# A four-layer graph attention kernel: the DMA queue's list is laid out anew, and three 512 KB transfers move apart

## The chip, the cores and the metric

The kernel runs on one core of one Trainium2 chip. The metric is the device time of one execution in microseconds (us), the median of several runs. Five engines work at once: TensorE (PE) multiplies matrices, VectorE (DVE), ScalarE (ACT) and GpSimd (POOL) do the elementwise work, and SyncE (SP) issues nearly all DMA transfers. Each engine runs its own list of instructions in order, and waits at a semaphore where it needs another engine's result.

## The reference

32 graphs of 512 nodes, each with 256 features per node, pass through four graph-attention layers that share one 512x512 adjacency matrix. After each layer the input is added and the sum is normalised.

```
x = layernorm(x + L0(x, adj))   # MLP, attention without mask (512 wide), MLP, attention with mask (256 wide)
x = layernorm(x + L1(x, adj))   # 8 heads, mask and prior
x = layernorm(x + L2(x, adj))   # 4 heads, mask
x = layernorm(x + L3(x, adj))   # 4 heads, mask

h = x @ W                                        # per head
e[i, j] = leaky_relu(f1[i] + f2[j], 0.2)         # f1 = h . a_src, f2 = h . a_dst
att = softmax(where(adj > 0, e, -9e15), axis=j)
out = elu(att @ h)
```

The kernel counts the attentions as layers 0 to 4: 0 and 1 are the two of L0 (wide, one head), 2 is L1 (8 heads), 3 is L2 and 4 is L3 (4 heads each).

## The kernel before

One graph is a round of work. A hardware loop runs over the graphs, software-pipelined: in one iteration the engines work at layer 0 for graph i, at layers 1 and 2 and the start of layer 3 for graph i-1, at the rest of layer 3 and at layer 4 for graph i-2, and store the result of graph i-3. Three iterations ahead of the loop and three behind it are written out, 28 run in the loop.

The order of the work on each engine is written out by hand in the table `SCHEDULE` (from L33), one list per engine. A word is a step, the numbers behind it are layer, head and tile, and each `~` ahead of it means one graph further back. `whole_iteration` (L428) walks the list. Nothing moves an instruction but this table: if a step has to wait, all that stands behind it in the same list waits too.

The steps of this case:

- `fw.l` (SP, L548): layer l's score rows f1, which ACT's step `rows.l` has put into SBUF, are written to a small DRAM buffer. It waits for `rows.l`.
- `f1.l.h` (SP, L560): the row of head h is read back from that buffer, spread over 128 partitions: a transfer of 256 KB into one of three buffers `f1_rows`. It waits for `fw.l` to have landed and for the buffer's last user to be done. The buffers go round in the order of the f1 steps in SP's list (`ring`, with `F1_RING = 3`), so the order also settles which row takes which buffer.
- `load_x`, `load_res` (SP, L526 and L535): the graph's input, 512 KB, once for layer 0 (`x_in`) and once for the residual after layer 1 (`xB`). `store_y` (L542): the result, 512 KB, after layer 4's normalisation `norm.4`.
- `step.l.h` (ACT, L1049): four activations of 128x512 make the comparison matrix of a head from its row. It waits for `f1.l.h`. `T.l.h` and `N.l.h` (DVE, L840 and L846) apply the mask; `heads` and `heads_n` (PE) multiply with the values.
- `score.0.1` and `score.1.1` (DVE, L703) read the single rows f1.0.0 and f1.1.0 of the wide layers, and `exps.0` and `exps.1` (ACT) work on what they leave.
- `rest1.3.0` and `rest1.3.1` (DVE, L834) prepare the values of layer 3; `rest1.3.1` stands behind `T.3.0` in DVE's list, and the first product of layer 3 on PE waits for it.

Around the turn of the loop ACT's list reads `... h.3.3 rows.3 | h.1.0 h.1.1 exps.3 h.1.2 h.1.3 step.3.0 step.3.1 rows.1 step.3.2 step.3.3 exps.1`, where the bar is the turn. In the middle of an iteration it reads `step.4.2 exps.2 h.0.1 h.0.2 h.0.3 rows.0 step.4.3 step.2.0 step.2.1 step.2.2 exps.0 step.2.3`. DVE's list reads there `T.4.3 ... rows.0.1 T.2.0 ... T.2.1 score.0.1 T.2.2 wide_weights.0.0`.

Of the kernel before, what the change touches and what calls it, by code (L numbers as in the profile page):

```python
# [31 lines left out]

SCHEDULE = {  # L33
    "sync": """
        load_x ~load_res ~~~store_y ~~f1.3.0 ~~f1.3.1 ~~f1.3.2 ~~f1.3.3 ~fw.1 ~f1.1.0 ~~fw.4 ~~f1.4.0 ~~f1.4.1
        ~~f1.4.2 ~fw.2 ~~f1.4.3 ~f1.2.0 fw.0 ~f1.2.1 ~f1.2.2 f1.0.0 ~f1.2.3 ~f1.2.4 ~f1.2.5 ~f1.2.6 ~f1.2.7
        ~fw.3""",
    "tensor": """
        ~~score.3 ~h.1.2 ~h.1.3 ~rows.1 ~~heads.3.0.0 ~~heads.3.1.0 ~score.1 ~~heads_n.3.0.0 ~~heads.3.2.0
        ~~heads_n.3.0.1 ~~heads_n.3.1.0 ~~heads_n.3.1.1 ~~heads.3.0.1 ~~heads.3.1.1 ~~heads_n.3.2.0  # L40
# [1245 lines left out]
```

## Time and profile before

| | before |
|---|---|
| time, median of 3 runs (lowest to highest) | 4594.74 us (4589.58 to 4597.59) |
| the profiled execution's own time | 4596.06 us |
| its span, first to last instruction | 4594.3 us |
| busy: PE, DVE, ACT, POOL | 88%, 81%, 57%, 20% |
| mean granted TensorE clock | 0.945 |
| moved by DMA | 217.07 MB, mean 47 GB/s |
| one round of the loop | 139.05 us, 28 of them between 479.7 and 4373.1 us |

All 28 rounds of the loop take the same time, so one of them, at 2146 to 2285 us of the span, can stand for the rest. Times in the rows below are microseconds from the start of the span. "Idle before" is how long an engine stood still ahead of an instruction, and the arrow names what ended that.

### The profile page before, as it was taken

To read this page: it belongs to the slowest core of one execution; us is meant where nothing else is said; L and a number is where in the kernel's file an instruction comes from. 1 tells how busy PE (TensorE), PEld (TensorE's weight loads), DVE (VectorE), ACT (ScalarE), POOL (GpSimd) and SP (SyncE) were. 2 spreads that over 40 slices of the span, in tenths; PEclk is the share of its full clock that TensorE was granted. 3 is DMA by queue.
4 is the path that set the end of the run, shared out by engine and by line. 5 is a ranking of instruction groups with operands and counts; after the bars stand their busy time and mean duration, and the time that the engine had idled before them with its cause. 6 is when DMAs were issued, how large, how long until landed. Compare 5 with 4: busy or idle time off the path is not lost.

```text
span 4594.3 us, 125942 instructions
## 1 busy us (share of the span) xinstructions
PE 4023.2 (88%) x48676; PEld 3115.3 (68%) x48676; DVE 3712.4 (81%) x7308; ACT 2595.9 (57%) x4935; POOL 927.6 (20%) x620
## 2 busy tenths in 40 slices
PE   6898888898888898888898888998888988888964
PEld 4677766677666677666677666777666776666763
DVE  5688878788878798788797788887787888787876
ACT  2556555656555656555565555565556565555552
POOL 0122211212212222212222112222112122122221
PEclk8999999999999999999999999999999999999987
DMA  2111111111111111111111111111111011111110
GB/s 71 43 32 56 56 39 46 57 32 57 52 41 48 55 34 57 48 43 50 52 36 57 43 41 57 42 47 55 41 46 57 32 57 50 43 48 55 34 50 29
DMA packets 145205, 217.07 MB, mean 47 GB/s; under 512 B 17824, under 2 KB 68768, under 8 KB 144608
## 3 DMA queue, kind: packets, MB, share of 16 engines
q1 hardware_dynamic: 143808, 208.58, 14.3%
q8 instruction: 439, 7.19, 0.6%
q14 instruction: 158, 1.29, 0.1%
q10 hardware_dynamic: 800, 0.00, 0.0%
HBM read 190.58 MB, written 17.96 MB: 45 GB/s over the span
## 4 chain that ended last, share of the span: by engine, by line
PE 49%; DVE 21%; issue 11%; DMA 8%; ACT 7%; SPq 2%; DVEq 1%; POOL 0%; ACTq 0%; POOLq 0%
PE bank L1122 27%; PE bank L1203 14%; DMA f_rows<-f_dram 7%; DVE tm L844 5%; ACT tm L1056 4%; PE bank L1114 3%; PE bank L1248 3%; DVE nm L850 3%; DVE regionB L830 2%; DVE zbA L741 2%; PE bank L1231 2%; DVE regionC L837 1%; DVE regionA L732 1%; ACT rows L1008 1%; DVE qB L876 1%
## 5 line engine op out<-in xcount | busy, mean ns | idle before, releaser
L1056 ACT ACTIVATE tm<-f_rows,steep 128x512 bf16<-128x512 f32 x2048 | 1288.1, 709 | 189.4 <-DMA f_rows<-f_dram 135.8
L1203 PE MATMUL bank<-regionC,tm 128*128 128x65 bf16 x12288 | 490.5, 203 | 280.3 <-DVE regionC L837 253.2
L1203 PEld LDWEIGHTS bank<-regionC,tm 128*128 128x128 bf16 x12288 | 459.6, 103 | 295.6 <-issue 288.6
L597 POOL TENSOR_TENSOR regionC<-regionC 128x520 bf16<-128x520 f32 x256 | 391.0, 1547 | 1073.1 <-DVE regionC L837 1073.1
L591 POOL TENSOR_TENSOR rstd<-ve,minus_half 128x4 f32<-128x4 f32 x128 | 141.2, 1103 | 2051.2 <-DVE ve L809 2051.2
L844 DVE TENSOR_TENSOR tm<-tm,maskT 128x2048 bf16<-128x2048 bf16 x256 | 353.5, 1381 | 183.7 <-ACT tm L1056 181.3
L1203 PE MATMUL bank<-regionC,nm 128*128 128x65 bf16 x12288 | 461.4, 196 | 45.3 <-DVE nm L850 45.3
L1122 PE MATMUL bank<-wx,regionA 128*128 128x256 f32 (+1 forms) x2048 | 464.5, 382 | 5.6 <-DVE wx L632 5.6
L1203 PEld LDWEIGHTS bank<-regionC,nm 128*128 128x128 bf16 x12288 | 426.2, 99 | 56.2 <-issue 28.8
L1122 PE MATMUL bank<-regionA 128*128 128x512 f32 x1024 | 461.1, 598 | 0.0
L1203 PEld LDWEIGHTS bank<-regionB,tm 128*128 128x128 bf16 x12288 | 400.7, 97 | 59.4 <-issue 49.8
L1122 PEld LDWEIGHTS bank<-wx,regionA 128*128 128x128 f32 x2048 | 383.9, 190 | 61.7 <-DVE wx L632 6.4
L1203 PE MATMUL bank<-regionB,tm 128*128 128x66 bf16 x12288 | 412.1, 193 | 12.7 <-DVE tm L844 12.7
L844 DVE TENSOR_TENSOR tm<-tm,priorT 128x2048 bf16<-128x2048 bf16 x256 | 353.0, 1379 | 3.3 <-ACT tm L1056 3.3
L1042 ACT ACTIVATE vhC<-hpC 128x512 f32<-128x512 f32 x128 | 79.7, 623 | 455.5 <-DVE hpC L896 455.5
L1122 PEld LDWEIGHTS bank<-regionA 128*128 128x128 f32 x1024 | 190.2, 191 | 216.6 <-issue 216.6
L850 DVE TENSOR_TENSOR nm<-maskT,tm 128x2048 bf16<-128x2048 bf16 x256 | 313.9, 1226 | 1.0
L597 POOL TENSOR_TENSOR regionB<-regionB 128x528 bf16<-128x528 f32 x128 | 236.7, 1868 | 206.3 <-DVE regionB L837 206.3
L1122 PE MATMUL bank<-wx,xTC 128*128 128x264 f32 x1024 | 250.2, 398 | 15.9 <-ACT xTC L958 15.9
L1122 PE MATMUL bank<-hB,regionB 128*128 128x259 f32 x1024 | 239.6, 385 | 3.1 <-DVE regionB L737 3.1
L680 DVE TENSOR_REDUCE mx<-rows 2x1 f32<-2x512 f32 (+2 forms) x160 | 107.8, 674 | 160.8 <-ACT rows L1008 159.8
L1122 PEld LDWEIGHTS bank<-wx,xTC 128*128 128x128 f32 x1024 | 186.4, 192 | 68.8 <-ACT xTC L958 38.7
(152 smaller groups left out, 6968.2 us busy)
## 6 DMA issues: line engine op xcount, KB each, us to landing
f_rows<-f_dram SPq DMA_DIRECT2D x576, 256.0 KB, 3.3
x_in<-in_x_dram SPq DMA_DIRECT2D x32, 512.0 KB, 4.0
xB<-in_x_dram SPq DMA_DIRECT2D x32, 512.0 KB, 5.7
out_dram<-tC SPq DMA_DIRECT2D x32, 512.0 KB, 7.2
w<-in_L_gnn_mlp_w_dram SPq DMA_DIRECT2D x2, 512.0 KB, 7.7
regionC<-in_adj_dram SPq DMA_DIRECT2D x1, 1024.0 KB, 8.2
wx<-in_L_gnn_W_fc_dram SPq DMA_DIRECT2D x1, 1024.0 KB, 9.6
f_dram<-rows SPq DMA_DIRECT2D x64, 2.0 KB
```

The costliest lines, as they stand in the source:

```text
L591: gp.tensor_tensor(ly.rstd[:, :], ly.ve[:, :], minus_half[:, :], ALU.pow).then_inc(ly.rstd_ready.sem, 1)
L597: gp.tensor_tensor(flat(x2, t), flat(x1, t), upper(x1, t), ALU.subtract).then_inc(L[l].rest2_ready.sem, 1)
L680: ins = dve.tensor_reduce(ly.mx[0:2 * H, :], fr[l], AX.X, ALU.max)
L741: dve.reciprocal(A.rden[:, :], bank(("den",))[:, :]).then_inc(rden_ready.sem, 1)
L830: dve.tensor_tensor(x0[:, two, :, a, 0:F], h, x0[:, two, :, a, F:F + 1].broadcast_to([P, 2, H, F]), ALU.mult).then_inc(ly.product_ready.se ...
L844: dve.tensor_tensor(x, x, mask, ALU.min).then_inc(L[l].T_ready.sem, 1)
L850: dve.tensor_tensor(nm[nm_slot[job]][:, :, :].rearrange("p t n -> p (t n)"), maskT[:, :, :].rearrange("p t n -> p (t n)"), tm[tm_slot["T", ...
L1056: act.activation(tm[tm_slot[job]][:, t, :], f1_rows[f1_slot["f1", l, h]][:, :], ACT.Relu, scale=STEEP, bias=L[l].steep[:, t, h:h + 1]).the ...
L1114: last = pe.transpose(out[:, n * P:(n + 1) * P], src[:, t, k * P:(k + 1) * P], ident[:, :])
L1122: last = pe.matmul(out[:, 0:n], lhsT(k), rhs(k), start=(k == 0), stop=(k == K - 1))
L1203: last = pe.matmul(out[:, t * n:(t + 1) * n], w[:, j, t * P:(t + 1) * P], x, start=(t == 0 and j == 0 and part == 0), stop=(t == NT - 1 an ...
L1248: last = pe.matmul(out[:, n * D:(n + 1) * D], Bs.xT[:, k, t * P:(t + 1) * P], woT[:, k, :], start=(k == 0), stop=(k == KD - 1))
```

## The change

Only SP's list differs. The lists of the four other engines are word for word the same, and so are all functions. One line is removed from the file, so a line number behind the table is one lower after the change.

```diff
     "sync": """
-        load_x ~load_res ~~~store_y ~~f1.3.0 ~~f1.3.1 ~~f1.3.2 ~~f1.3.3 ~fw.1 ~f1.1.0 ~~fw.4 ~~f1.4.0 ~~f1.4.1
-        ~~f1.4.2 ~fw.2 ~~f1.4.3 ~f1.2.0 fw.0 ~f1.2.1 ~f1.2.2 f1.0.0 ~f1.2.3 ~f1.2.4 ~f1.2.5 ~f1.2.6 ~f1.2.7
-        ~fw.3""",
+        ~~f1.3.2 load_x ~fw.1 ~~f1.3.3 ~f1.1.0 ~~~store_y ~~fw.4 ~~f1.4.0 ~~f1.4.1 ~~f1.4.2 ~fw.2 ~f1.2.0 fw.0
+        ~f1.2.1 ~~f1.4.3 ~f1.2.2 ~f1.2.3 f1.0.0 ~f1.2.4 ~f1.2.5 ~f1.2.6 ~f1.2.7 load_res ~fw.3 ~f1.3.0 ~f1.3.1""",
```

A step with one `~` less at the end of the list is the same step as one with one `~` more at the start of the next iteration. So `load_res` now stands ahead of `fw.3`, f1.3.0 and f1.3.1 stand right behind it and ahead of the turn of the loop, `load_x` stands behind f1.3.2, and `store_y` behind f1.1.0. Besides that `fw.1` stands ahead of f1.3.3, f1.4.3 has moved behind `fw.0` and f1.2.1, and f1.0.0 behind f1.2.3.

First place: SP at the turn of the loop. Before, these rows follow the turn; `f1_dram3` is layer 3's buffer in DRAM, `t_ready2_` the residual of layer 2, `norm_steps4_` the normalisation of layer 4.

```order
L532 ISA [waits product_done_xT_0]
L532 DMA x_in<-in_x_dram 128x4x256
L537 REGISTER_ALU
L539 ISA [waits t_ready2_]
L539 DMA xB<-in_x_dram 128x4x256
L543 ISA
L545 ISA [waits norm_steps4_]
L545 DMA out_0_dram<-tC 128x4x256
L406 ISA
L565 ISA [waits step_ready2_]
L566 DMA f1_rows0<-f1_dram3 128x512 [waits f1_written3_]
```

After the change the rows of layer 3 come ahead of the turn, behind the write of that buffer.

```order
L536 ISA
L538 DMA xB<-in_x_dram 128x4x256 [waits t_ready2_]
L557 DMA f1_dram3<-rows 4x512 [waits step_ready3_,rows_out3_]
L405 REGISTER_ALU
L565 DMA f1_rows1<-f1_dram3 128x512 [waits step_ready2_,f1_written3_]
L405 REGISTER_ALU
L565 DMA f1_rows2<-f1_dram3 128x512 [waits step_ready2_,f1_written3_]
```

Between the write of `f1_dram3` and its first reading back no large transfer is left.

Second place: SP right behind the first place, up to layer 1's row; `rows_out1_` is ACT's step `rows.1`, `step_ready3_` the steps of layer 3. Before:

```order
L566 DMA f1_rows2<-f1_dram3 128x512 [waits step_ready2_,f1_written3_]
L406 REGISTER_ALU
L566 DMA f1_rows0<-f1_dram3 128x512 [waits step_ready3_,f1_written3_]
L552 ISA
L558 DMA f1_dram1<-rows 1x512 [waits col_steps1_,rows_out1_]
L406 REGISTER_ALU
L565 REGISTER_ALU [waits step_ready3_]
L566 DMA f1_rows1<-f1_dram1 128x512 [waits f1_written1_]
```

After:

```order
L531 DMA x_in<-in_x_dram 128x4x256
L551 ISA
L557 DMA f1_dram1<-rows 1x512 [waits col_steps1_,rows_out1_]
L405 REGISTER_ALU
L565 DMA f1_rows1<-f1_dram3 128x512 [waits step_ready3_,f1_written3_]
L405 REGISTER_ALU
L564 REGISTER_ALU [waits step_ready3_]
L565 DMA f1_rows2<-f1_dram1 128x512 [waits f1_written1_]
L542 ISA
L544 ISA [waits norm_steps4_]
L544 DMA out_0_dram<-tC 128x4x256
```

The fourth row of layer 3 now stands behind the write of layer 1's row, which waits for `rows.1`; the store has come to stand behind both.

Third place: SP in the middle of an iteration, from layer 4's last row (`f1_dram4`) or layer 2's first (`f1_dram2`) to layer 0's row (`f1_dram0`). Before:

```order
L566 DMA f1_rows2<-f1_dram4 128x512 [waits step_ready4_,f1_written4_]
L566 DMA f1_rows0<-f1_dram2 128x512 [waits step_ready4_,f1_written2_]
L552 ISA
L558 DMA f1_dram0<-rows 1x512 [waits col_steps0_,rows_out0_]
L406 ISA
L565 REGISTER_ALU [waits step_ready4_]
L566 DMA f1_rows1<-f1_dram2 128x512 [waits f1_written2_]
L406 REGISTER_ALU
L566 DMA f1_rows2<-f1_dram2 128x512 [waits step_ready4_,f1_written2_]
L406 ISA
L565 REGISTER_ALU [waits step_ready2_]
L566 DMA f1_rows0<-f1_dram0 128x512 [waits f1_written0_]
```

After:

```order
L565 DMA f1_rows0<-f1_dram2 128x512 [waits step_ready4_,f1_written2_]
L557 DMA f1_dram0<-rows 1x512 [waits col_steps0_,rows_out0_]
L565 DMA f1_rows1<-f1_dram2 128x512 [waits step_ready4_,f1_written2_]
L565 DMA f1_rows2<-f1_dram4 128x512 [waits step_ready4_,f1_written4_]
L405 REGISTER_ALU
L565 DMA f1_rows0<-f1_dram2 128x512 [waits step_ready2_,f1_written2_]
L405 ISA
L564 ISA [waits step_ready2_]
L565 DMA f1_rows1<-f1_dram2 128x512 [waits f1_written2_]
L405 REGISTER_ALU
L564 REGISTER_ALU [waits step_ready4_]
L565 DMA f1_rows2<-f1_dram0 128x512 [waits f1_written0_]
```

Layer 4's last row now stands behind the write that waits for `rows.0`, and layer 0's row stands behind layer 2's fourth, which waits for the buffer that `step.2.1` frees.

## Rows read from the trace of the kernel before

**Rows 1.** The page: the chain that ended last, its shares by line.

```profile
PE bank L1122 27%; PE bank L1203 14%; DMA f_rows<-f_dram 7%; DVE tm L844 5%; ACT tm L1056 4%; PE bank L1114 3%; PE bank L1248 3%; DVE nm L850 3%; DVE regionB L830 2%; DVE zbA L741 2%; PE bank L1231 2%; DVE regionC L837 1%; DVE regionA L732 1%; ACT rows L1008 1%; DVE qB L876 1%
```

**Rows 2.** The chain in order of time: start, length, what; turn of the loop.

```profile
2149.85 7.56 DMA f_rows<-f_dram
```

**Rows 3.** SP's timeline, turn of the loop: start, length, what, count.

```profile
2145.74 0.26 SPq L558 DMA_DIRECT2D f_dram<-rows  x1
...
2148.15 0.40 SPq L545 DMA_DIRECT2D out_dram<-tC  x1
2148.82 10.35 SPq L566 DMA_DIRECT2D f_rows<-f_dram  x4
```

**Rows 4.** ACT's timeline: h.1.3, then step.3.0 with step.3.1.

```profile
2151.42 0.39 ACT L958 ACTIVATE hB<-bank 128x258 f32<-128x258 f32 x1 [0.48 <-PE bank L1122]
2156.21 5.01 ACT L1056 ACTIVATE tm<-f_rows,steep 128x512 bf16<-128x512 f32 x8 [4.41 <-DMA f_rows<-f_dram]
```

**Rows 5.** Waits of ACT (total us, times, longest): loop; then one round's start, first, eighth, last.

```profile
ACT tm L1056 <- DMA f_rows<-f_dram: 117.6, 56, 5.2
...
ACT tm L1056 <- DMA f_rows<-f_dram: 5.2, 1, 5.2
...
ACT tm L1056 <- DMA f_rows<-f_dram: 2.1, 1, 2.1
...
ACT tm L1056 <- DMA f_rows<-f_dram: 2.7, 1, 2.7
```

**Rows 6.** PE's timeline: first products of layer 3, and later ones.

```profile
2161.32 3.68 PE L1203 MATMUL bank<-regionC,tm 128*128 128x65 bf16 x64 [8.87 <-DVE regionC L837]
...
2167.54 2.17 PE L1203 MATMUL bank<-regionC,nm 128*128 128x65 bf16 x64
...
2170.52 1.18 PE L1203 MATMUL bank<-regionC,nm 128*128 128x65 bf16 x32
```

**Rows 7.** SP's timeline: fw.1; fw.4 with its rows; the rows behind fw.0.

```profile
2161.85 0.24 SPq L558 DMA_DIRECT2D f_dram<-rows  x1
...
2198.95 0.26 SPq L558 DMA_DIRECT2D f_dram<-rows  x1
2200.35 1.33 SPq L566 DMA_DIRECT2D f_rows<-f_dram  x3
...
2219.85 21.09 SPq L566 DMA_DIRECT2D f_rows<-f_dram  x8
```

**Rows 8.** Issue to landing of single rows: f1.4.0, f1.4.1, f1.2.1.

```profile
DMA to landing us min/median/max: 3.4/3.4/3.4
...
DMA to landing us min/median/max: 3.6/3.6/3.6
...
DMA to landing us min/median/max: 3.1/3.1/3.1
```

**Rows 9.** DVE's timeline: T.3.3, and the first reader of the store's end.

```profile
2167.58 1.21 DVE L844 TENSOR_TENSOR tm<-tm,maskT 128x2048 bf16<-128x2048 bf16 x1
...
2182.04 0.68 DVE L916 SCALAR_TENSOR_TENSOR tC<-hpC,xC 128x512 f32<-128x512 f32 x1
```

**Rows 10.** ACT's timeline: step.4.3 with step.2.0 to step.2.2, then exps.0.

```profile
2219.22 10.04 ACT L1056 ACTIVATE tm<-f_rows,steep 128x512 bf16<-128x512 f32 x16
2234.06 0.21 ACT L1024 ACTIVATE u<-u 128x4 f32<-128x4 f32 x1 [4.80 <-DVE u L698]
```

**Rows 11.** DVE's timeline: T.4.3, and score.0.1, which reads f1.0.0.

```profile
2226.56 1.49 DVE L844 TENSOR_TENSOR tm<-tm,maskT 128x2048 bf16<-128x2048 bf16 x1
...
2233.94 0.48 DVE L703 TENSOR_SCALAR zbA<-f_rows,M 128x512 f32<-128x512 f32 x1
```

**Rows 12.** Windows: stretch, length, PE, PEld, DVE, ACT, POOL, PEclk, DMA, GB/s.

```profile
2154.00:2155.00 1.00, 0.00 (x0) 0.00 (x0) 0.00 (x0) 0.00 (x0) 1.00 (x2) 0.89 1.01 386
2164.00:2165.00 1.00, 1.00 (x20) 0.91 (x17) 1.00 (x3) 1.00 (x3) 1.00 (x1) 0.50 0.49 170
```

**Rows 13.** ACT's timeline: step.3.0 in the first iteration behind the loop.

```profile
4381.35 5.01 ACT L1056 ACTIVATE tm<-f_rows,steep 128x512 bf16<-128x512 f32 x8 [4.55 <-DMA f_rows<-f_dram]
```

## The prediction

> **What bounds the kernel now.** I read the page's chain first. It is shared among TensorE, VectorE and others, but its third item is no computation: the row transfers f_rows<-f_dram hold 7% of the span [rows 1]. Going along the chain in order of time shows where: at the turn of the loop the chain leaves the engines, passes through SP's list and sits 7.56 us in one such transfer [rows 2]. SP's own timeline says why it is so long. The write of layer 3's rows (fw.3) goes out at 2145.74; then x_in, xB and the store go out, the last at 2148.15, and f1.3.0 only at 2148.82, behind 1.5 MB on the same queue [rows 3]. ACT has finished h.1.3 at 2151.81 and stands until 2156.21, 4.41 us, for that row [rows 4]. DVE's T.3.0 waits for ACT, rest1.3.1 stands behind T.3.0, and PE stands 8.87 us before the first product of layer 3 [rows 6]. At this place every engine waits for this one row, so a shorter wait shortens the round.
>
> ACT's waits, read for the first 20 us of each of the 28 rounds of the loop, are 5.2 us in the first, 2.1 us in the eighth, the shortest, 2.7 us in the last, and 96.4 us in all 28, a mean of 3.44 us; the rest of the loop's 117.6 us, 21.2 us, is a short wait for f1.4.0 [rows 5].
>
> **The change part by part.** No transfer is added or taken away, and the lists of the other engines stay, so all of it is in when each transfer is issued.
>
> *The row f1.3.0 (a gain).* It now stands right behind fw.3. A row needs the write of its layer to have landed: from fw.4 to f1.4.0 that takes 2200.35 - 2198.95 = 1.40 us [rows 7], with the same four rows. f1.3.0 would go out at 2145.74 + 1.40 = 2147.14 and, with the 3.4 us that f1.4.0 takes [rows 8], land at 2150.54. ACT is ready at 2151.81, so step.3.0 waits for h.1.3 and no longer for the row, and the whole wait goes: 3.44 us a round. f1.3.1 and f1.3.2 follow within about 1.5 us and are needed 2.5 and 5.6 us after step.3.0's start; covered. Bounds: 2.1 us, the shortest wait [rows 5]; and no more than 2156.21 - 2150.54 = 5.67 us can go, if all else at the turn came earlier too. I take the mean.
>
> *The row f1.3.3 (a loss).* It now stands behind fw.1, which waits for rows.1 on ACT. Before, fw.1 went out 2161.85 - 2156.21 = 5.64 us after step.3.0's start [rows 4, 7]; with step.3.0 at 2151.85 that is 2157.49. f1.3.3 goes out some 0.4 us later (an estimate: one issue of 0.24 us and a register instruction) and lands 3.4 us on, at 2161.3. step.3.3 could have begun 2.5 us after step.3.2 at 2157.5, that is at 2160.0: ACT waits 1.3 us, and step.3.3 ends at 2163.8. DVE would want T.3.3 at 2167.58 - 4.36 = 2163.22 [rows 9] and is late by 0.6 us; queued behind it are score.1.1 and N.3.2, for which the PE products at 2170.52 [rows 6] had next to no room. I take 0.4 us, between nothing and 1.3 us.
>
> *The rows f1.4.3 and f1.0.0 (a loss).* f1.2.1 goes out behind fw.0 as before, at 2219.85 [rows 7]. f1.4.3 had gone out some 10 us earlier; it now follows 0.5 us behind (three issues take 1.33 us [rows 7]) and as second of a run lands in 3.6 us [rows 8]: at 2223.95. ACT wanted it for step.4.3 at 2219.22 [rows 10] and waits 4.7 us. Behind step.4.3 stand step.2.0 to step.2.2, exps.0 and step.2.3. That wait is nearly covered: ACT had stood 4.80 us before exps.0 [rows 10], and DVE asks for step.4.3's result (four activations of 10.04 / 16 = 0.63 us, done at 2226.46) at 2226.56 [rows 11]. But f1.0.0 now stands behind f1.2.3, which needs the buffer of step.2.1. Twelve activations from 2223.95 put step.2.1's end at 2231.48; f1.2.3 goes out 0.15 us later, f1.0.0 0.5 us after that, at 2232.13, and lands 3.4 to 3.6 us on, at 2235.5 to 2235.7. DVE read it for score.0.1 at 2233.94 [rows 11], with DVE busy before and after: it now waits 1.6 to 1.8 us, and T.2.2, the wide weights, exps.0 and step.2.3 move by as much. I take 1.7 us. Bounds: nothing, if DVE has room behind it, and 4.7 us, if the whole of ACT's wait gets through.
>
> *The large transfers.* Their own moves I cost at nothing. load_res waits for layer 2's residual, from which fw.3's rows are computed later, so it cannot hold fw.3 up. load_x's data is wanted in the next iteration's layer 0 only; it goes out after all three early rows. store_y goes out behind f1.1.0, at about 2159, and its end is first asked for at 2182.04 [rows 9], with room for three landings of the present kind.
>
> The Trainium skill speaks against this arithmetic in one point: DMA: Bandwidth & Descriptors, section Latency and other measured facts, puts the HBM's access latency at 0.2 us on average and 2 us under high load. By that rule a row beside a 512 KB transfer could land up to some 2 us later than the rows I took, an estimate from that page; the trace has rows of a run of three at 3.4 and 3.6 us [rows 8], which shows no such step, but under light traffic. It bears on the third rival.
>
> *Sum.* A round of the loop: -3.44 + 0.4 + 1.7 = -1.34 us; times 28 is -37.5 us. The iteration ahead of the loop has the same steps: -1.3 us. The first behind it has ACT's wait of 4.55 us [rows 13] and no layer 0: -4.55 + 0.4 = -4.1 us. Together -43 us. The profiled execution took 4596.06 us (its span is 4594.3 us), so 4553 us; it lies 1.3 us above the median of the runs, which changes nothing here.
>
> **Rivals.**
>
> 1. *The clock stays up.* PE's last product before the pause ended at 2161.32 - 8.87 = 2152.45; in 2154 to 2155 the granted clock falls (0.89), and in 2164 to 2165, with PE at work again, it is still 0.50, the 1.2 GHz level [rows 12]. 64 products take 3.68 us there and 2.17 us at the full level [rows 6]. If the pause, 8.87 - 4.36 = 4.5 us, becomes too short for the fall, another 1.5 us a round go, 42 us: 4511 us. Against it: the clock fell about 2.4 us into the pause, before the new one would end. TensorE: Matmul & The Clock Gate, section Why this matters for your kernels, in the Trainium skill says that a wait for DMA inside a loop drops the clock, and a shorter pause is its advice; whether this one is short enough no row shows.
>
> 2. *The late rows are hidden.* If DVE's wait for f1.0.0 is made up behind it (VectorE instructions stretched to 1.49 us [rows 11] that run at 1.21 us elsewhere [rows 9] may shrink when they start later), the 1.7 us fall away: -43 - 29 * 1.7 = -92, 4504 us.
>
> 3. *The rows in mid-round cost more than the turn gives (slower).* A chain of two landings, f1.4.3 and f1.0.0, sets when score.0.1 runs, and each microsecond that they land later is one of the round. The break-even is 1.34 us for both together. At 4.6 us each, 2.0 us in all later than taken, the round is 0.66 us longer: 28 * 0.66 + 0.66 - 4.1 = +15, 4611 us. For it: a row behind large transfers takes over 7 us [rows 2]. Against it: no large transfer is near those two rows.
>
> 4. *Gain and loss cancel.* If the turn gives only the smallest wait of the loop, 2.1 us, because ACT and PE are next in line at the turn, -2.1 + 0.4 + 1.7 = 0 remains: with the ends about 4592 us.
>
> **How the numbers follow.** Forecast 50%, around 4535 to 4572 us by the bounds of f1.3.3 and half a microsecond either way on the 1.7. Rival 1 14%, rival 2 12%, rival 3 11%, rival 4 13%. A measurement can tell about 0.2% (9.2 us) from no change: faster means below 4585.5 us, slower above 4603.9 us. Faster gets the forecast and rivals 1 and 2 with a little of rival 4, 78%; slower rival 3, 10%; the same the rest, 12%. The range reaches from rival 2 to rival 4: 4502 to 4592 us.
>
> **What would show it.** Right: ACT's wait for f_rows at the turn is gone or under 0.5 us and the row lands 3 to 4 us after its issue; ACT waits 1 to 1.5 us before step.3.3 and 4 to 5 us before step.4.3; DVE waits 1.5 to 2 us for f_rows before L702 (L703 before); a round takes 137.7 us. Wrong: PE still stands over 7 us before layer 3's products, or DVE waits before T.4.3, or a round takes 139 us or more.

## The result, and the profile after

The changed kernel takes 4560.83 us (4553.67 to 4564.72, 4 runs), the kernel before beside it 4595.23 us (4589.58 to 4597.59). The ratio is 0.9925, 95% interval [0.9908, 0.9942]: 34.4 us faster, where 43 were forecast. The time lies inside the stated range.

The page of the changed kernel, chain by line, against [rows 1]: the row transfers have gone from 7% to 6% of a shorter span, and TensorE's matmuls at L1121 have gone up from 27% to 34%.

```profile
PE bank L1121 34%; PE bank L1202 10%; ACT tm L1055 8%; DMA f_rows<-f_dram 6%; DVE tm L843 3%; PE bank L1247 2%; PE bank L1113 2%; DVE zbA L740 2%; PE bank L1230 2%; PE bank L1158 1%; ACT rows L1007 1%; DVE regionC L836 1%; PE bank L1165 1%; ACT xTC L957 1%; DVE qB L875 1%
```

The waits of the whole kernel (total us, times, longest) show a wait that has moved more than it has gone. ACT now waits longer for rows in all than before (251.1 us; it was 135.8 us) in a kernel that is faster; PE waits less at layer 3 (162.4 us; it was 253.2 us), and DVE waits for f1.0.0 once a round, which before it did in no round of the loop. Before:

```profile
PE bank L1203 <- DVE regionC L837: 253.2, 32, 9.7
...
ACT tm L1056 <- DMA f_rows<-f_dram: 135.8, 64, 5.2
```

After:

```profile
ACT tm L1055 <- DMA f_rows<-f_dram: 251.1, 130, 5.7
...
PE bank L1202 <- DVE regionC L836: 162.4, 32, 8.9
...
DVE zbA L702 <- DMA f_rows<-f_dram: 41.4, 32, 2.7
```

SP's timeline of the changed kernel in one round, against [rows 3, 7]: load_res, then fw.3, three rows 1.47 us behind it, load_x behind those, fw.1, two rows, the store.

```profile
2123.13 0.39 SPq L538 DMA_DIRECT2D xB<-in_x_dram  x1
2135.19 0.26 SPq L557 DMA_DIRECT2D f_dram<-rows  x1
2136.66 1.77 SPq L565 DMA_DIRECT2D f_rows<-f_dram  x3
2138.76 0.39 SPq L531 DMA_DIRECT2D x_in<-in_x_dram  x1
2146.75 0.24 SPq L557 DMA_DIRECT2D f_dram<-rows  x1
2147.18 1.04 SPq L565 DMA_DIRECT2D f_rows<-f_dram  x2
2148.56 0.40 SPq L544 DMA_DIRECT2D out_dram<-tC  x1
```

ACT's timeline in the same round, against [rows 4, 10]: step.3.0 follows h.1.3 with no wait; step.3.3 waits 1.94 us for f1.3.3; step.4.3 waits 4.31 us for f1.4.3, and step.2.2 0.95 us.

```profile
2140.84 0.39 ACT L957 ACTIVATE hB<-bank 128x258 f32<-128x258 f32 x1 [0.48 <-PE bank L1121]
2141.12 4.99 ACT L1055 ACTIVATE tm<-f_rows,steep 128x512 bf16<-128x512 f32 x8
...
2151.26 2.56 ACT L1055 ACTIVATE tm<-f_rows,steep 128x512 bf16<-128x512 f32 x4 [1.94 <-DMA f_rows<-f_dram]
...
2209.92 7.47 ACT L1055 ACTIVATE tm<-f_rows,steep 128x512 bf16<-128x512 f32 x12 [4.31 <-DMA f_rows<-f_dram]
2218.34 2.56 ACT L1055 ACTIVATE tm<-f_rows,steep 128x512 bf16<-128x512 f32 x4 [0.95 <-DMA f_rows<-f_dram]
```

DVE's timeline in the same round: T.3.0 and rest1.3.1 at the turn, then T.3.3 [rows 9], then T.4.3 without a wait and score.0.1 with one of 1.22 us [rows 11].

```profile
2143.70 1.64 DVE L843 TENSOR_TENSOR tm<-tm,maskT 128x2048 bf16<-128x2048 bf16 x1 [0.57 <-ACT tm L1055]
2145.27 2.08 DVE L836 TENSOR_TENSOR regionC<-regionC 128x1040 f32<-128x1040 f32 x1
...
2153.85 1.23 DVE L843 TENSOR_TENSOR tm<-tm,maskT 128x2048 bf16<-128x2048 bf16 x1 [0.18 <-ACT tm L1055]
...
2212.72 1.49 DVE L843 TENSOR_TENSOR tm<-tm,maskT 128x2048 bf16<-128x2048 bf16 x1
...
2221.41 0.49 DVE L702 TENSOR_SCALAR zbA<-f_rows,M 128x512 f32<-128x512 f32 x1 [1.22 <-DMA f_rows<-f_dram]
```

PE's first products of layer 3 in that round, against [rows 6]: the pause is 5.62 us and no longer 8.87, and the 64 products still take 3.68 us.

```profile
2147.50 3.68 PE L1202 MATMUL bank<-regionC,tm 128*128 128x65 bf16 x64 [5.62 <-DVE regionC L836]
```

One round shows the places, but the rounds are not all alike, though it says above that they take the same time: before the change they take 137.3 to 140.3 us, so the sizes are read over all 28. The table gives, for the profiled execution of each kernel, how long after fw.3's start in SP's timeline the named instruction starts, as the mean over the loop's rounds (28; for "middle only" 27), and the round from one fw.3 to the next. The kernels on the right are those of the experiments. Each column is one execution, and executions of one kernel differ by up to 13 us, that is by up to 0.5 us a round; the one of "GpSimd later" is the longest of its five, 10.7 us above their median.

| us after fw.3 | before | changed | turn only | middle only | f1.4.3 back | GpSimd later | large behind | rest1 first |
|---|---|---|---|---|---|---|---|---|
| step.3.0, ACT | 10.38 | 6.72 | 6.93 | 10.33 | 6.79 | 7.01 | 7.08 | 6.65 |
| first product of layer 3, PE | 15.49 | 12.48 | 12.45 | 15.44 | 12.55 | 12.11 | 12.49 | 11.53 |
| transpose of x_in, PE | 29.92 | 27.20 | 26.94 | 29.83 | 27.20 | 28.21 | 26.95 | 27.16 |
| fw.0, SP | 73.55 | 70.94 | 70.50 | 73.52 | 71.10 | 71.87 | 70.60 | 70.70 |
| score.0.1's reading of f1.0.0, DVE | 88.06 | 86.88 | 85.13 | 89.50 | 85.63 | 87.77 | 85.18 | 85.23 |
| round | 139.07 | 137.87 | 136.19 | 140.49 | 136.61 | 138.75 | 136.19 | 136.23 |

Read down the second column against the first: 3.66 us are won at step.3.0, 3.01 are left at the first product, 2.72 at the transpose of x_in, 2.61 at fw.0, and 1.18 behind score.0.1. The round is 1.20 us shorter; 28 rounds make 33.6 us.

### The profile page after: what moved, and what is told of

Its sections match the earlier page's. It is cut to its first block, busy times and chain, and to the rows that moved or that the text cites. A ratio compares the mean times of both kernels' runs of the same rounds, so it can differ in the third digit from the quotient of the medians.

```text
span 4560.1 us, 125886 instructions
## 1 busy us (share of the span) xinstructions
PE 4035.2 (88%) x48676; PEld 3118.7 (68%) x48676; DVE 3733.0 (82%) x7308; ACT 2593.7 (57%) x4935; POOL 930.1 (20%) x620
## 4 chain that ended last, share of the span: by engine, by line
PE 54%; ACT 11%; DVE 10%; issue 8%; DMA 6%; SPq 1%; DVEq 1%; ACTq 0%; POOL 0%; POOLq 0%
PE bank L1121 34%; PE bank L1202 10%; ACT tm L1055 8%; DMA f_rows<-f_dram 6%; DVE tm L843 3%; PE bank L1247 2%; PE bank L1113 2%; DVE zbA L740 2%; PE bank L1230 2%; PE bank L1158 1%; ACT rows L1007 1%; DVE regionC L836 1%; PE bank L1165 1%; ACT xTC L957 1%; DVE qB L875 1%
## 5 line engine op out<-in xcount | busy, mean ns | idle before, releaser
L1055 ACT ACTIVATE tm<-f_rows,steep 128x512 bf16<-128x512 f32 x2048 | 1291.9, 710 | 286.5 <-DMA f_rows<-f_dram 251.1
L1202 PE MATMUL bank<-regionC,tm 128*128 128x65 bf16 x12288 | 492.0, 203 | 191.3 <-DVE regionC L836 162.4
L1121 PE MATMUL bank<-wx,regionA 128*128 128x256 f32 (+1 forms) x2048 | 464.5, 382 | 7.3 <-DVE wx L631 7.3
L1121 PE MATMUL bank<-regionA 128*128 128x512 f32 x1024 | 461.1, 598 | 0.0
L843 DVE TENSOR_TENSOR tm<-tm,maskT 128x2048 bf16<-128x2048 bf16 x256 | 365.8, 1429 | 84.8 <-ACT tm L1055 83.9
L1121 PEld LDWEIGHTS bank<-wx,regionA 128*128 128x128 f32 x2048 | 383.9, 190 | 63.4 <-DVE wx L631 8.1
L1121 PEld LDWEIGHTS bank<-regionA 128*128 128x128 f32 x1024 | 190.2, 191 | 216.6 <-issue 216.6
L1121 PE MATMUL bank<-wx,xTC 128*128 128x264 f32 x1024 | 250.7, 399 | 15.9 <-ACT xTC L957 15.9
L1121 PE MATMUL bank<-hB,regionB 128*128 128x259 f32 x1024 | 240.6, 386 | 3.0 <-DVE regionB L736 3.0
L1121 PEld LDWEIGHTS bank<-wx,xTC 128*128 128x128 f32 x1024 | 186.7, 192 | 69.0 <-ACT xTC L957 38.7
```

The lines of the kernel that those rows point to most:

```text
L843: dve.tensor_tensor(x, x, mask, ALU.min).then_inc(L[l].T_ready.sem, 1)
L1055: act.activation(tm[tm_slot[job]][:, t, :], f1_rows[f1_slot["f1", l, h]][:, :], ACT.Relu, scale=STEEP, bias=L[l].steep[:, t, h:h + 1]).the ...
L1121: last = pe.matmul(out[:, 0:n], lhsT(k), rhs(k), start=(k == 0), stop=(k == K - 1))
L1202: last = pe.matmul(out[:, t * n:(t + 1) * n], w[:, j, t * P:(t + 1) * P], x, start=(t == 0 and j == 0 and part == 0), stop=(t == NT - 1 an ...
```

## The experiments

All kernels were timed beside the kernel before, 4600.28 us for the first four and 4599.66 us for the last two. Unless it says otherwise a diff is against the changed kernel's list of SP, cut to what differs.

**The turn alone.** The middle of the round as before, f1.3.3 ahead of fw.1.

```diff
-        ~~f1.3.2 load_x ~fw.1 ~~f1.3.3 ~f1.1.0 ~~~store_y
+        ~~f1.3.2 load_x ~~f1.3.3 ~fw.1 ~f1.1.0 ~~~store_y
...
-        ~fw.2 ~f1.2.0 fw.0 ~f1.2.1 ~~f1.4.3 ~f1.2.2 ~f1.2.3 f1.0.0
+        ~fw.2 ~~f1.4.3 ~f1.2.0 fw.0 ~f1.2.1 ~f1.2.2 f1.0.0 ~f1.2.3
```

> Only the turn of the loop is laid out anew (the three large transfers move, f1.3.0 and f1.3.1 stand right behind fw.3); the middle of the round is as before, and f1.3.3 stands ahead of fw.1 as before. Theory A (the turn gives about 2.6 to 2.9 us a round and the middle takes 1.4 us back): no wait of DVE for f1.0.0, a round of about 136.3 us, some 4513 us in all. Theory B (what was lost in the changed kernel was lost at the turn itself, by TensorE or VectorE being next in line there, and the wait at f1.0.0 only fills room that was free): a round of 137.5 us or more, 4545 us or more.

Measured: 4511.57 us, ratio 0.9809 [0.9794, 0.9824]. Theory A, to 2 us. A round is 136.19 us, and what is won at the turn (2.98 us at the transpose of x_in) is still there behind score.0.1 (2.93 us) and at the end (2.88 us). ACT's waits for rows are 33.0 us in the whole kernel, in this line of its waits:

```profile
ACT tm L1056 <- DMA f_rows<-f_dram: 33.0, 37, 2.5
```

**The middle alone.** The turn as before. The diff is against the kernel before.

```diff
-        ~fw.2 ~~f1.4.3 ~f1.2.0 fw.0 ~f1.2.1 ~f1.2.2 f1.0.0 ~f1.2.3
+        ~fw.2 ~f1.2.0 fw.0 ~f1.2.1 ~~f1.4.3 ~f1.2.2 ~f1.2.3 f1.0.0
```

> Only the middle is laid out anew (f1.4.3 behind fw.0 and f1.2.1, f1.0.0 behind f1.2.3); the turn is as before. Theory A: DVE waits 1.2 to 1.5 us for f1.0.0 and all of it stays, a round of about 140.5 us, some 4637 us in all. Theory B (the wait is made up behind it): 4595 us, a round of 139.1 us in spite of the wait.

Measured: 4644.17 us, ratio 1.0099 [1.0083, 1.0114]. Theory A: 44 us slower (37 expected), the round 1.42 us longer. ACT's and DVE's timelines show the same three waits as in the changed kernel, and nothing makes them up.

```profile
2250.99 7.46 ACT L1056 ACTIVATE tm<-f_rows,steep 128x512 bf16<-128x512 f32 x12 [4.48 <-DMA f_rows<-f_dram]
2259.43 2.56 ACT L1056 ACTIVATE tm<-f_rows,steep 128x512 bf16<-128x512 f32 x4 [0.97 <-DMA f_rows<-f_dram]
...
2262.56 0.49 DVE L703 TENSOR_SCALAR zbA<-f_rows,M 128x512 f32<-128x512 f32 x1 [1.32 <-DMA f_rows<-f_dram]
```

The two halves of the change add up: 4511.57 - 4600.28 = -88.7 us and 4644.17 - 4600.28 = +43.9 us make -44.8 us; both together were measured at -34.4 us beside their own runs of before. The 10 us between the two are little more than the uncertainty of each of these differences, 7 to 8 us; f1.3.3 behind fw.1, which is in neither half, costs part of them, as the next kernel shows.

**f1.4.3 back.** The changed kernel with that one row behind fw.2 again; f1.0.0 stays behind f1.2.3.

```diff
-        ~fw.2 ~f1.2.0 fw.0 ~f1.2.1 ~~f1.4.3 ~f1.2.2 ~f1.2.3 f1.0.0
+        ~fw.2 ~~f1.4.3 ~f1.2.0 fw.0 ~f1.2.1 ~f1.2.2 ~f1.2.3 f1.0.0
```

> The changed kernel with one row moved back: f1.4.3 stands right behind fw.2 as before; f1.0.0 stays behind f1.2.3, f1.3.3 behind fw.1. Theory A (the loss in the middle is a chain that begins with step.4.3's late row): ACT waits for no row in the middle, f1.0.0 lands ahead of its reader though it stands behind f1.2.3, and the time is that of the kernel with the turn alone, about 4513 to 4520 us, a round of 136.4 us. Theory B (the place of f1.0.0 behind f1.2.3 is enough): DVE still waits about 1 us for it, about 4555 us.

Measured: 4520.21 us, ratio 0.983 [0.9815, 0.9845]. Theory A, at the upper edge of its range. DVE's wait for f1.0.0 falls from 41.4 us in 32 times to 3.5 us in 2, though f1.0.0 stands where the change put it:

```profile
DVE zbA L703 <- DMA f_rows<-f_dram: 3.5, 2, 1.9
```

So the loss in the middle begins with f1.4.3 behind fw.0; with that row in time, f1.0.0 behind f1.2.3 costs nothing there. The reverse, f1.4.3 late and f1.0.0 ahead of f1.2.3, was not run. f1.0.0 would then take the buffer that step.2.1 frees, at 2217.39 in the round shown, go out some 0.15 us later and land 3.3 us on, at about 2220.8; DVE asks for it at 2221.41 - 1.22 = 2220.19. By this estimate about half of its wait would have stayed.

The kernel also gives a size for f1.3.3 behind fw.1: at the transpose of x_in it is 0.26 us behind the turn alone (27.20 against 26.94), and its time is 8.6 us above that kernel's, 0.3 us a round.

**GpSimd later.** In the changed kernel GpSimd's rest2.3.0 and rest2.3.1 wait for both rest1 pieces.

```diff
-                    gp.wait_ge(L[l].rest1_ready.sem, L[l].rest1_ready.upto(r, t // 2 + 1))
+                    gp.wait_ge(L[l].rest1_ready.sem, L[l].rest1_ready.upto(r, 2 if l == 3 else t // 2 + 1))
```

> The changed kernel, where GpSimd's first two pieces of layer 3's rest2 wait for both of DVE's rest1 pieces and not for the first alone, so that GpSimd is idle while DVE runs T.3.0 and rest1.3.1. Theory A (these two are stretched from 1.23 and 1.25 to 1.64 and 2.08 us because GpSimd works beside them): they go back to about 1.25 us each, and the first product of layer 3 starts about 0.65 us (mean) to 1.2 us earlier after fw.3 than in the changed kernel (12.48 us mean). The round may gain as much, or lose it again if TensorE then waits for rest2. Theory B (they are stretched by the row transfers that land at the same time): they stay at about 1.6 and 2.1 us, and nothing starts earlier.

Measured: 4581.53 us, ratio 0.9959 [0.9946, 0.9973]: slower than the changed kernel's 0.9925. On the stretch in question it is theory A all the same. From step.3.0 to the first product it takes 12.11 - 7.01 = 5.10 us, against 5.76 in the changed kernel and 5.11 before. After fw.3 the first product starts only 0.37 us earlier, less than the 0.65 us expected, because step.3.0 itself starts 0.29 us later in this execution. DVE's timeline has T.3.0 and rest1.3.1 at 1.23 and 1.24 us, and so it is in the mean of the 28 rounds (1.23 us each), though the rows of layer 3 land as in the changed kernel:

```profile
2154.19 1.23 DVE L843 TENSOR_TENSOR tm<-tm,maskT 128x2048 bf16<-128x2048 bf16 x1 [2.02 <-ACT tm L1055]
2155.33 1.24 DVE L836 TENSOR_TENSOR regionC<-regionC 128x1040 f32<-128x1040 f32 x1
...
2161.84 2.00 DVE L849 TENSOR_TENSOR nm<-maskT,tm 128x2048 bf16<-128x2048 bf16 x1
```

But GpSimd's four pieces now lie beside DVE's later work (N.3.1 takes 2.00 us; it was 1.21), and PE waits for them:

```profile
2156.64 8.11 POOL L596 TENSOR_TENSOR regionC<-regionC 128x520 bf16<-128x520 f32 x4 [17.95 <-DVE regionC L836]
```

```profile
2164.81 2.17 PE L1202 MATMUL bank<-regionC,nm 128*128 128x65 bf16 x64 [1.68 <-POOL regionC L596]
```

**The three transfers together, behind the rows.** The kernel before with one move; diff against it.

```diff
-        load_x ~load_res ~~~store_y ~~f1.3.0 ~~f1.3.1 ~~f1.3.2 ~~f1.3.3 ~fw.1 ~f1.1.0
+        ~~f1.3.0 ~~f1.3.1 ~~f1.3.2 load_x ~load_res ~~~store_y ~~f1.3.3 ~fw.1 ~f1.1.0
```

> The kernel before with one move: the three 512 KB transfers stay together, but stand behind f1.3.2 and not ahead of f1.3.0; rows, buffers and the middle of the round are as before. Theory A (it counts only that no large transfer stands between fw.3 and f1.3.0): ACT's wait at the turn is gone, f1.3.3 behind 1.5 MB still lands in time, and the time is that of the kernel with the turn alone, 4505 to 4520 us. Theory B (the three have to be apart): f1.3.1 to f1.3.3 land late beside 1.5 MB, ACT waits there, 4530 us or more.

Measured: 4508.69 us, ratio 0.9804 [0.9787, 0.982]. Theory A; it cannot be told from the turn alone (0.9809), and both beat the changed kernel and the kernel before. SP's timeline shows the three back to back, and f1.3.3 behind them; ACT's shows step.3.2 with step.3.3 without a wait.

```profile
2245.70 1.31 SPq L566 DMA_DIRECT2D f_rows<-f_dram  x3
2247.35 0.39 SPq L532 DMA_DIRECT2D x_in<-in_x_dram  x1
2248.07 0.38 SPq L539 DMA_DIRECT2D xB<-in_x_dram  x1
2248.79 0.40 SPq L545 DMA_DIRECT2D out_dram<-tC  x1
2254.57 0.35 SPq L566 DMA_DIRECT2D f_rows<-f_dram  x1
```

```profile
2251.94 4.99 ACT L1056 ACTIVATE tm<-f_rows,steep 128x512 bf16<-128x512 f32 x8
2257.57 5.01 ACT L1056 ACTIVATE tm<-f_rows,steep 128x512 bf16<-128x512 f32 x8
```

So it does not matter that the three stand apart. It matters that none stands between fw.3 and f1.3.0.

**rest1.3.1 first.** The kernel with the turn alone, and in VectorE's list:

```diff
-        ~~products.3.0 ~~products.3.1 ~~rest1.3.0 ~~T.3.0 ~~rest1.3.1
+        ~~products.3.0 ~~products.3.1 ~~rest1.3.0 ~~rest1.3.1 ~~T.3.0
```

> The kernel with the turn alone, and in VectorE's list rest1.3.1 stands ahead of T.3.0, in the time in which VectorE waits for ACT's first step of layer 3. Theory A (after the turn's change VectorE's order T.3.0, rest1.3.1, stretched by GpSimd beside it, sets when TensorE starts at layer 3): the first product starts 0.8 to 1.5 us earlier after fw.3, the round is shorter by about as much, 4470 to 4490 us. Theory B (VectorE as a whole is the bound behind it, so only the order of its waits changes): under 0.3 us a round, 4503 us or more.

Measured: 4513.12 us, ratio 0.9807 [0.9791, 0.9823]. The first product does start 0.92 us earlier, as theory A has it, and at the transpose of x_in all of it is gone again (27.16 against 26.94), so for the time theory B holds. In its trace PE's first product no longer waits for rest1 but for T.3.0, and DVE waits 1.22 us for ACT before T.3.0 and 0.67 us before T.3.1:

```profile
2125.41 3.82 PE L1203 MATMUL bank<-regionC,tm 128*128 128x65 bf16 x64 [3.43 <-DVE tm L844]
```

```profile
2123.39 1.78 DVE L844 TENSOR_TENSOR tm<-tm,maskT 128x2048 bf16<-128x2048 bf16 x1 [1.22 <-ACT tm L1056]
2125.84 1.32 DVE L844 TENSOR_TENSOR tm<-tm,maskT 128x2048 bf16<-128x2048 bf16 x1 [0.67 <-ACT tm L1056]
```

GpSimd's four pieces, of which the last two wait for rest1.3.1, now lie beside T.3.0 and T.3.1; in the mean of the 28 rounds these take 1.82 and 1.79 us (1.46 and 1.22 with the turn alone).

```profile
2121.09 6.98 POOL L597 TENSOR_TENSOR regionC<-regionC 128x520 bf16<-128x520 f32 x4 [13.80 <-DVE regionC L837]
```

So ACT's steps or GpSimd beside VectorE can be what takes the gain back; neither was tried by itself.

## Why the prediction was right, and where its sizes were off

*The row f1.3.0.* Right. It was to go out 1.40 us after fw.3 and land in 3.4 us; in the round shown it goes out after 1.47 us and lands in 3.4 us, and in 27 of the 28 rounds step.3.0 no longer waits for it. (The 7.56 us of [rows 2] are f1.3.2's, issued at 2149.85; f1.3.0 itself took 7.3 us. Nothing hangs on it.) The gain at step.3.0 is 3.66 us a round, forecast 3.44. That the large transfers ahead of it were the cause, and not their standing together, is shown by the kernel that keeps them together behind the rows.

*What the forecast left out at the turn.* It carried the whole gain at step.3.0 through to PE. Between the two 0.65 us are lost (5.76 us from step.3.0 to the first product; 5.11 before), because the earlier step puts T.3.0 and rest1.3.1 into the time in which GpSimd works at rest2.3.0 and rest2.3.1; before, they came after it. The timelines of GpSimd and DVE before:

```profile
2153.78 2.06 POOL L597 TENSOR_TENSOR regionC<-regionC 128x520 bf16<-128x520 f32 x2 [13.42 <-DVE regionC L837]
...
2158.80 1.23 DVE L844 TENSOR_TENSOR tm<-tm,maskT 128x2048 bf16<-128x2048 bf16 x1 [5.09 <-ACT tm L1056]
2159.94 1.23 DVE L837 TENSOR_TENSOR regionC<-regionC 128x1040 f32<-128x1040 f32 x1
```

GpSimd's timeline of the changed kernel:

```profile
2143.21 3.04 POOL L596 TENSOR_TENSOR regionC<-regionC 128x520 bf16<-128x520 f32 x2 [13.39 <-DVE regionC L836]
```

The round shown is one of the worse: in the mean of the 28 rounds T.3.0 goes from 1.22 to 1.57 us and rest1.3.1 from 1.23 to 1.54 us, together the 0.65 us that are lost. With GpSimd moved out of the way the stretch takes 5.10 us again. The Trainium skill, SBUF — State Buffer, section Who interferes with whom, says that a VectorE instruction with two inputs in SBUF contends with a GpSimd instruction that reads SBUF. The trace agrees in that all get longer together in this round: T.3.0, begun 0.5 us after GpSimd, by 0.41 us, rest1.3.1 by 0.85 us, and GpSimd's two pieces by 0.98 us.

*The row f1.3.3.* Right in kind, and a little too high: 0.4 us forecast, 0.26 to 0.3 us measured. In the round shown its landing took 4.0 us and ACT waited 1.94 us; in the mean of the 28 rounds it is 3.6 us and 1.57 us, where 3.4 and 1.3 were forecast. T.3.3 waits 0.47 us for ACT in the mean (0.18 us in the round shown): VectorE by then has only 3.13 of step.3.0's 3.66 us (T.3.2 begins 15.55 us after fw.3, 18.68 before), so part of ACT's wait falls into time that VectorE had lost already.

*The rows f1.4.3 and f1.0.0.* Right in the links that it names, 1.43 us where 1.7 were taken: from fw.0 to score.0.1 it takes 15.94 us, 14.51 before. ACT's wait of 4.31 us (4.7 forecast) is covered at T.4.3, as argued, and comes through by f1.0.0, for which DVE waits 1.21 us in the mean (1.6 to 1.8 forecast). One wait was not foreseen: step.2.2's, 1.18 us in the mean, for f1.2.2; in the round shown it is hidden, since T.2.2 stands behind score.0.1. f1.2.1 went out 0.33 us behind fw.0 and not 0.51, and f1.4.3 landed in 3.4 us and not 3.6; that is most of the difference.

*The sum.* A round was forecast 1.34 us shorter and is 1.20. That the two lie so close is in part luck: the 0.65 us that the forecast left out at the turn are nearly made up for by a gain at step.3.0 that is 0.22 us larger and by losses that are smaller, some 0.1 us at f1.3.3 and 0.27 us in the middle. The ends were wrong: -5.4 us forecast, -0.6 measured. The kernel writes out four iterations ahead of the loop (`range(LAGS + 1)`, with three lags), not three as is said above, and the forecast counted one. fw.3 stands in SP's timeline in the second, the third and the fourth of them and in the loop's last iteration, before

```profile
207.16 0.26 SPq L558 DMA_DIRECT2D f_dram<-rows  x1
...
342.44 0.26 SPq L558 DMA_DIRECT2D f_dram<-rows  x1
...
479.07 0.26 SPq L558 DMA_DIRECT2D f_dram<-rows  x1
...
4373.01 0.26 SPq L558 DMA_DIRECT2D f_dram<-rows  x1
```

and after the change

```profile
208.15 0.26 SPq L557 DMA_DIRECT2D f_dram<-rows  x1
...
344.20 0.26 SPq L557 DMA_DIRECT2D f_dram<-rows  x1
...
480.47 0.26 SPq L557 DMA_DIRECT2D f_dram<-rows  x1
...
4340.82 0.26 SPq L557 DMA_DIRECT2D f_dram<-rows  x1
```

Up to the second iteration's fw.3, where no row of layers 3 and 4 has been read yet, 0.99 us are lost. The third has gain and loss and takes 0.77 us more than before. The fourth, the one that was counted, gives back 0.36 us and not 1.3. From fw.0 to fw.3 the third and the fourth lose 2.4 and 2.3 us, a round of the loop 1.41 us. Behind the loop 2.0 us are won (4594.3 - 4373.01 = 221.3 us; 4560.1 - 4340.82 = 219.3 us) and not 4.1; the cause of that stays open.

*The signs.* The row's landing (3.4 us), the wait gone at step.3.0, the wait before step.4.3 (4.4 us in the mean) and the round (137.87 us, 137.7 forecast) came as said. The wait before step.3.3 is a little longer than the 1 to 1.5 us named, and that of DVE for f1.0.0 shorter than its 1.5 to 2 us.

*The rivals.* The clock does not stay up (rival 1). The changed kernel's windows (stretch, length, PE, PEld, DVE, ACT, POOL, PEclk, DMA, GB/s), against [rows 12], have it fall in the shorter pause too, and still at 0.50, 1.2 GHz, when the products run; over all rounds the first 64 products take 3.63 us, 3.62 before.

```profile
2144.00:2145.00 1.00, 0.00 (x0) 0.00 (x0) 1.00 (x1) 1.00 (x3) 1.00 (x2) 0.79 0.00 0
...
2148.00:2149.00 1.00, 1.00 (x22) 1.00 (x20) 0.97 (x2) 1.00 (x3) 1.00 (x1) 0.50 0.46 160
```

The late rows are not hidden (rival 2): the middle alone costs 44 us. Nor do they land later than taken (rival 3): 3.4 us for f1.4.3 and 3.3 us for f1.0.0. Gain and loss do not cancel (rival 4), but it was right that something next in line takes back a part, 0.65 us; that was VectorE beside GpSimd, not ACT or PE.

## What to carry to other kernels

In a list that is issued in order, put the small transfer that somebody waits for ahead of the large ones that nobody waits for, and price the whole chain that follows a late row: buffer, next row, reader. A row whose own reader has room (f1.4.3) can still cost the round, through the steps behind its reader, the buffer that they free late and the row that is issued behind that. When an engine's wait goes, look what it now runs beside: the time won at one engine is lost in part where two engines' work begins to overlap, and the total of a wait tells nothing of the time (ACT's nearly doubled while the kernel became faster).

## What the runs showed of the hardware

Over the 28 rounds the 256 KB row f1.3.0 landed in 6.1 to 8.1 us (7.2 in the mean) behind 1.5 MB on its queue, and in 3.1 to 3.6 us (3.3) right behind fw.3. The second and the third row there are slower even so: f1.3.1 and f1.3.2 landed in 3.3 to 5.2 us in the changed kernel. A VectorE instruction on 128x1040 float32 took 1.24 us alone and 2.08 us beside GpSimd.
